# Moving the bias of the second dense layer from TensorE to GpSimd in the first pass of a graph network kernel

### What does this kernel compute?

```python
def _L0_gnn_ref(h6_all, edge_index, edge_weight, W, b, W1, b1, W2, b2):
    ...
    xw = h6_all @ W
    msgs = xw[col_sl] * norm[:, None]
    h7 = jax.ops.segment_sum(msgs, row_sl, num_segments=N) + b
    h = jax.nn.relu(h7 @ W1 + b1)
    out = h @ W2 + b2
    return out
...
x = _layernorm(x + _L0_gnn_ref(x, edge_index, edge_weight, L0_gnn_W, L0_gnn_b, ...), axis=-1)
x = _layernorm(x + _L1_gnn_ref(...), axis=-1)
x = _layernorm(x + _L2_gnn_ref(...), axis=-1)
x = _layernorm(x + _L3_gnn_ref(...), axis=-1)
```

### Which lines change?

The bias row is loaded into all 128 partitions (`b2_all`) in place of three, and its split into three bf16 parts is gone. `product_z` has two products per tile in place of three. GpSimd has a new step `add_b2`: three slots after a group's gather it adds the bias to the group's loaded rows in place, and the residual sum on VectorE waits for it in place of the load.

```diff
-        bias3 = {n: keep(f"bias3_{n}", [3, RW], BF16) for n in ("b2", "fc", "c6", "c7", "bp")}
+        bias3 = {n: keep(f"bias3_{n}", [3, RW], BF16) for n in ("fc", "c6", "c7", "bp")}
...
+        b2_all = keep("b2_all", [P, D])
...
-                (raw3["b2"][:, :], spread(a["L0_b2"], 3)), (raw3["fc"][:, :], spread(a["L1_bias"], 3)),
+                (b2_all[:, :], spread(a["L0_b2"], P)), (raw3["fc"][:, :], spread(a["L1_bias"], 3)),
...
-                for n in ("b2", "fc", "bp"):
+                for n in ("fc", "bp"):
                     in_three(n, raw3[n][:, :])
...
+                    def add_b2(k, u):
+                        b = u % 3
+                        pool.wait_ge(x_landed[b], 16 * (turn(k, u, 3) + 1))
+                        nc.gpsimd.tensor_tensor(x_in[:, b, :, :], x_in[:, b, :, :], b2_all[:, None, :].broadcast_to([P, GN, D]), ALU.add).then_inc(x_biased, 1)
...
-                    straight(NG, [(gather, 0), (find, 0), (add_bias, 7)], U)
+                    straight(NG, [(gather, 0), (find, 0), (add_b2, 3), (add_bias, 7)], U)
...
                         for j in range(GN):
-                            nc.tensor.matmul(ps_h[:, j, 0:D], ones3[:, :], bias3["b2"][:, 0:D], start=True, stop=False)
                             for c in range(2):
-                                last = nc.tensor.matmul(ps_h[:, j, 0:D], zt[:, s, c, j * P:(j + 1) * P], w2[:, c, :], start=False, stop=c == 1)
+                                last = nc.tensor.matmul(ps_h[:, j, 0:D], zt[:, s, c, j * P:(j + 1) * P], w2[:, c, :], start=c == 0, stop=c == 1)
                         last.then_inc(z_made, 1)
...
                     def residual(k, u):
                         g, b = group(k, u), u % 3
-                        dve.wait_ge(x_landed[b], 16 * (turn(k, u, 3) + 1))
+                        dve.wait_ge(x_biased, g + 1)
                         dve.wait_ge(z_made, g + 1)
```

More of the change, by code:

```diff
@@ L206, in weights @@
             ln_cols = ph.sb("ln_cols", [P, 2, 2, P])
-            raw3 = {n: ph.sb(f"raw3_{n}", [3, D]) for n in ("b2", "fc", "bp")}
+            raw3 = {n: ph.sb(f"raw3_{n}", [3, D]) for n in ("fc", "bp")}
             w6t, w7t = ph.sb("w6t", [P, 2, D]), ph.sb("w7t", [P, 2, D])
@@ L1421, in first_pass @@
                     [ph.sem(f"{n}_stored{b}") for b in range(2)] for n in ("x1", "h2a", "h2b", "x3"))
-                (mix_steps, mixed, z_turned, z_flat, z_made, r1_done, r2_done, x2_biased, a_turned, a_flat, a_made, a_taken,
+                (mix_steps, mixed, x_biased, z_turned, z_flat, z_made, r1_done, r2_done, x2_biased, a_turned, a_flat, a_made, a_taken,
                  b_turned, b_flat, b_made, b_taken, r3_done, again_rooted, again_steps) = (ph.sem(n) for n in (
-                     "mix_steps", "mixed", "z_turned", "z_flat", "z_made", "r1_done", "r2_done", "x2_biased", "a_turned", "a_flat", "a_made", "a_taken",
+                     "mix_steps", "mixed", "x_biased", "z_turned", "z_flat", "z_made", "r1_done", "r2_done", "x2_biased", "a_turned", "a_flat", "a_made", "a_taken",
                      "b_turned", "b_flat", "b_made", "b_taken", "r3_done", "again_rooted", "again_steps"))
```

### What did one profiled run look like?

One profiled execution on the slowest core, in us unless ns is written; L12 is line 12 of the kernel. 1 busy time (PEld: TensorE's weight loads), 2 busy tenths in 40 slices (PEclk: granted clock), 3 DMA queues, 4 the chain that ended last, 5 costly groups with the idle time before them and its releaser, 6 DMA issues. The chain is left out here.

```text
span 8589.0 us, 105522 instructions
## 1 busy us (share of the span) xinstructions
PE 5250.4 (61%) x26204; PEld 4183.8 (49%) x26204; DVE 4840.2 (56%) x12539; ACT 3705.6 (43%) x7706; POOL 4211.8 (49%) x3512
## 2 busy tenths in 40 slices
PE   1893008999999899999889507300900284086077
PEld 0783006777777688888767406200800152054044
DVE  6100137877777677777711476227506794385388
ACT  0352026777888655555522106300600385264233
POOL 1775768666666355555477303540071124502677
PEclk9896559999999999999988659755955587597588
DMA  1572166666777455555455378747965785697586
GB/s 47 182 252 93 56 197 201 230 218 226 242 239 239 173 194 191 190 192 195 159 183 195 126 248 307 241 150 250 343 202 177 271 322 201 213 346 243 193 315 248
DMA packets 623021, 1823.89 MB, mean 212 GB/s; under 512 B 104876, under 2 KB 240306, under 8 KB 622606
## 3 DMA queue, kind: packets, MB, share of 16 engines
q1 hardware_dynamic: 494398, 1558.12, 51.4%
q0 software_dynamic: 126016, 255.86, 10.8%
q10 hardware_dynamic: 2448, 8.23, 0.3%
HBM read 945.66 MB, written 884.01 MB: 213 GB/s over the span
## 5 line engine op out<-in xcount | busy, mean ns | idle before, releaser
L1787 PE MATMUL second_ps_h<-w,second_t 128*128 128x256 f32 x3136 | 712.1, 380 | 14.3 <-ACT second_t L1849 6.7
L1787 PEld LDWEIGHTS second_ps_h<-w,second_t 128*128 128x128 f32 x3136 | 581.8, 190 | 89.1 <-issue 9.4
L1483 POOL DMA_INDIRECT first_got<-sums,first_xw_in x392 | 430.0, 1097 | 360.1 <-PE first_ps_t L1509 247.1
L1762 POOL TENSOR_TENSOR second_x<-second_h3a_out,b_all 128x1024 f32<-128x1024 f32 x98 | 232.3, 2370 | 654.2 <-DVE second_x L1898 609.3
L1071 DVE SCALAR_TENSOR_TENSOR sum_run<-sum_run,not_first_d,sum_rows 128x256 f32<-128x256 f32 x588 | 285.0, 485 | 355.7 <-ACT sum_rows L1032 283.7
L1085 PE MATMUL sum_carry<-sum_run,carry_mat_d 128*128 128x256 f32 x6 | 3.7, 715 | 745.6 <-DVEq L1074 745.6
L1544 PE MATMUL first_ps_h<-w,first_zt 128*128 128x256 f32 x1568 | 453.0, 412 | 0.0
L989 POOL DMA_INDIRECT sum_rows<-h3b,loc x196 | 189.0, 964 | 477.5 <-DVEq L1042 418.0
L1555 PE MATMUL first_ps_h<-wa,first_at 128*128 128x264 f32 x1568 | 374.9, 393 | 48.8 <-DVE first_x_in L1668 41.4
L1787 PE MATMUL second_ps_h<-wp,second_tp 128*128 128x256 f32 x1568 | 363.5, 385 | 43.2 <-DVE second_h3a_out L1876 37.6
L1567 PE MATMUL first_ps_h<-wb,first_bt 128*128 128x264 f32 x1568 | 365.5, 386 | 6.3 <-ACT first_h2a_out L1628 5.0
(11 more groups left out here) (428 smaller groups left out, 16827.7 us busy)
## 6 DMA issues: line engine op xcount, KB each, us to landing
sums<-sum_run SPq DMA_DIRECT2D x112, 896.0 KB, 4.0
x<-first_x_out SPq DMA_DIRECT2D x196, 512.0 KB, 6.8
xw<-project_rows SPq DMA_DIRECT2D x98, 528.0 KB, 3.0
first_xw_in<-xw SPq DMA_DIRECT2D x98, 528.0 KB, 4.8
h2a<-first_h2a_out SPq DMA_DIRECT2D x98, 528.0 KB, 7.9
h2b<-first_h2b_out SPq DMA_DIRECT2D x98, 528.0 KB, 6.2
project_x<-in_x SPq DMA_DIRECT2D x98, 512.0 KB
first_x_in<-in_x SPq DMA_DIRECT2D x98, 512.0 KB, 6.0
```

The source lines that it names most:

```text
L1483: nc.gpsimd.indirect_dma_start(out=got[:, b, j, :], out_offset=None, in_=sums[:, :], in_offset=bass.IndirectOffsetOnAxis(ap=xw_in[:, b, j, ...
L1762: nc.gpsimd.tensor_tensor(x4[:, u, :, :], h3a_out[:, u % 2, :, :], b6_all[:, None, :].broadcast_to([P, GN, D]), ALU.add).then_inc(u6_done, 1)
L1787: last = nc.tensor.matmul(buf[:, j // 2, (j % 2) * D:(j % 2 + 1) * D], v[:, c, j * P:(j + 1) * P], w[:, c, :], start=c == 0, stop=c == 1)
```

### What were the times without the change?

| | |
|---|---|
| time, median of 3 runs | 8622.51 us (8582.19 to 8623.18) |
| profiled execution, time | 8590.78 us |
| profiled execution, span | 8589.0 us |
| busy over the span | PE 61%, PEld 49%, DVE 56%, ACT 43%, POOL 49% |
| first pass | about 1290 to 2880 us of the span |
| busy in the first pass (1590 us) | PE 1468.68, DVE 1229.95, ACT 1235.43, POOL 1057.41 us |
| granted TensorE clock in the first pass | 0.88 in its first 160 us, then 0.98 to 1.00 |

### What was expected?

VectorE's chain from one second-layer product to the next was to become the limit, with GpSimd almost without pause. A gain of 21 us, less some waits on GpSimd, gave net about -15 us: 8607 us, range 8545 to 8695.

### Faster or slower?

Slower: a run takes 2.1% more time than it did.

The changed kernel took 8794.92 us (median of 4 runs, 8787.49 to 8800.84) against 8622.85 us for the kernel before: 1.0209 times as long, 95% interval 1.0182 to 1.0236. The profiled execution has a span of 8794.6 us.

The account below looks back on a forecast made before the run.

Parts of the forecast that it names:

- 21 us gained less a net of 15: Whole kernel: 0.35 us gained in some 60 of 98 groups, -21 us; with stalls and waits on GpSimd, net about -15 us.
- What the removed product is worth: TensorE, second dense layer: the product takes 1.1 us of a group, only about 0.35 us on the path, none in disturbed groups.
- GpSimd's slack: GpSimd's gather waits 2.9 us per group for TensorE; the new sum takes about 2.38 us, so about 0.5 us remains.
- Where the sum falls: GpSimd beside VectorE: if GpSimd sets the pace, the new sum falls just ahead of the residual, where little is stopped.
- The way named for the other side: VectorE's chain: the second sum stops it in most groups, about 1 us each, kernel about 8710 us; slower overall had 0.28.
- the wait for GpSimd: GpSimd's sum must land before VectorE's residual sum; some waits on GpSimd come in, with no size given.

### Why was the prediction wrong?

The main cause: GpSimd's new sum hurts in two ways, neither of which is its time. It reads SBUF and so stops VectorE's two-operand instructions ahead of the residual sum, and the residual sum must wait for its place in GpSimd's list. With a fill that reads nothing and that nobody waits for, as long as the sum and at the same place, the kernel took 8568.05 us (0.9953 of before), against 8794.92 us (1.0209) for the changed kernel. With the reads kept and the wait gone it took 1.0101, with the wait kept and the reads gone 1.0107: each is worth about 1.5% by itself over that fill. In the trace of the changed kernel the longer stops show in the groups 16 to 46 of the 98, the wait in the groups behind them. In all the new sum cost about 2.5%, some 210 us, over the kernel with neither sum nor product (0.9962 of before), where the prediction had 6 us: 21 us gained less a net of 15.

- **What the removed product is worth: right as long as there is no sum.** The prediction put 0.35 us of its 1.1 us per group on the path, 21 us in all. Without product and without sum the kernel took 8592.6 us, 0.9962 of before, about 33 us less. About half of the 1.1 us went into longer waits of TensorE for the residual sum: 90.1 us against 40.6 us in 1300 us. Beside the sum it is worth more: with the product put back next to GpSimd's sum the kernel took 8863.59 us, 1.0293 of before against 1.0209, about 70 us.

- **GpSimd's slack: the step that failed first.** The prediction took the 2.9 us per group for which GpSimd's gathers wait, as a mean, for room that a sum of 2.4 us could use. The length of the sum was right (2372 ns), and the fill that nobody waited for shows that there was room. But the sum stands behind the gathers and the lookups in a list done in order, and the lookups come seven at a time in every other group: from the first gather, which waits for TensorE's transposes, to the end of the sum it took 17.6 us (2614.80 to 2632.39 us). The residual waited 2.50 us for it there, and TensorE's transposes, for which the next gathers wait, came later in turn. This wait takes the time per group in the groups 46 to 92 from 15.14 us (fill, not waited for) to 17.41 us (fill, waited for). It also delays the first residual of the pass from 1305.8 to 1329.0 us.

- **Where the sum falls: the second step that failed.** The prediction had it just ahead of the residual, where little is stopped. That holds for the first 16 groups, where hardly a step was stopped (0.06 us a group), and again for the later ones, where the residual then pays with the wait. In the groups 16 to 46 the new sum and the old one stand one right behind the other over VectorE's norm factors, and a step of 128x4 elements takes 5.24 us instead of 0.16; in those 30 groups there are 15 stops of over 3 us. With the row lookups between the two sums the longest stop of that step there was 2.29 us, and the time per group fell from 18.92 to 16.84 us.

- **The way named for the other side: right in kind, too small.** It had the second sum stop VectorE for about 1 us in most groups, for 8710 us. The stops are rarer and longer, up to 5.3 us for that step, and the wait for GpSimd, which the prediction mentioned without a price, added as much again.

- **The clock was left out.** After a pause of 5.88 us TensorE's next block took 6.40 us, after one of 0.70 us 3.80 us, and the mean record of that product, the first attention product, went from 395 to 469 ns. This lengthens the chain behind each stop. No run separates it from the pauses that cause it. The missing product brings a little of it too (412 ns without product and sum), but that kernel is still faster than the one before.

### What carries over to other kernels?

Before work goes to GpSimd, ask three things that a mean of its idle time does not tell: what stands ahead of it in the same list in the worst group, who waits for its result there, and whether it reads SBUF while VectorE runs two-operand instructions on the chain. Stops of instructions off the chain cost little here: the fastest kernel here had 2.85 us of them a group, and the slower changed kernel 2.65 us. Two such sums in a row stop VectorE for the length of both, so keep them apart or away from the short steps that a long chain hangs on. A stand-in of the same length that reads nothing, or that nobody waits for, tells the two prices apart in two runs.

### What was not expected of the hardware?

Two adjacent sums on GpSimd leave VectorE no gap: the second starts at 2040.07 us, the first ends at 2040.14 us, and the small step waits for both (2037.24 to 2042.48 us). The step's record also begins 0.52 us before that of the first sum (2037.76 us), so its duration is longer than the two sums together. A residual sum that reads PSUM and SBUF was not lengthened beside a GpSimd sum: at 2597.65 us it took 1.22 us while the old bias addition ran. The other direction shows too: in the changed kernel, 1400 to 2800 us, the 47 gathers that GpSimd issued while VectorE added two SBUF operands of 128x1024 took 1.87 us on the mean, the 244 that met no such sum 0.98 us, and the 50 issued during a residual sum, which has one operand in PSUM, 0.96 us. No run separates this from what else happens at those times.
